# A transformer pair on eight cores: rounding step of the feed-forward weights, order of the last four head projections, and order of the front of the feed-forward stage

### What does this kernel compute?

```python
x = x + _L0_xattn_ref(_layernorm(x), ctx, ctx, L0_xattn_W_q, W_k, W_v, W_o)   # 16 heads of 64, causal, 77 keys
x = x + _L0_ffn_ref(_layernorm(x), w1, b1, w2, b2)                            # h = gelu(x @ w1 + b1); h @ w2 + b2
x = x + _L1_xattn_ref(_layernorm(x), ctx, w_q, w_kv, w_proj, w_rel)           # 16 heads of 16, relative bias
x = x + _L1_ffn_ref(_layernorm(x), gamma, beta, mu, scale, w1, b1, w2, b2)    # soft mixture of 16 experts
```

### What was edited?

It does four things. The four pieces of feed-forward weights are rounded by ScalarE in steps 9 to 12. VectorE splits pieces 0 and 1 in steps 10 and 11, piece 2 after the statistics of batch 0, and piece 3 in the feed-forward stage, after `mu_unit`; TensorE waits for two pieces before the first hidden tile and for four before the first tile of the second product. The last four pairs of heads are projected first for batch 0 and then for batch 1. At the front of the feed-forward stage 15 transposes of the identity (`stay_warm`) are left out, and the sums of squares, keys, values, transposes and first hidden tiles stand in another order, with the rounding of `mu` two hidden tiles later. SyncE's part is untouched.

```diff
-            def project(t):
+            def project(t, batches):
                 pe.wait_ge(ot_lo, t + 1)
                 pe.wait_ge(wo_ready, t * PIECES // HP + 1)
-                for b in range(B):
+                for b in batches:
...
-                    if t == HP - 1 and b < B - 1:
-                        last.then_inc(proj_done, 1)
-                last.then_inc(proj_done, 1)
+                if t < GROUP or t == HP - 1:
+                    last.then_inc(proj_done, 1)
...
-            for s in range(STEPS):
+            for s in range(LAG_P + GROUP):
...
-                    project(s - LAG_P)
+                    project(s - LAG_P, range(B))
                 if here(s - LAG_V):
                     weigh_values(s - LAG_V)
+
+            for t in range(LAG_P + GROUP - LAG_V, HP):
+                weigh_values(t)
+            for b in range(B):
+                for t in range(GROUP, HP):
+                    project(t, (b,))
...
-                if 0 <= s - 10 < 4:
-                    round_ffn(s - 10)
+                if 0 <= s - 9 < 4:
+                    round_ffn(s - 9)
...
-                if 0 <= s - 10 < 4:
+                if 0 <= s - 10 < 2:
                     split_ffn(s - 10)
...
-                dve.wait_ge(proj_done, HP + b)
+                dve.wait_ge(proj_done, GROUP + b + 1)
                 x = st.x[:, b, :, :].rearrange("p q e -> p (q e)")
                 nc.vector.tensor_tensor(x, p_bank[b][:, :], x, ALU.add).then_inc(x_done, 1)
                 ln.statistics(dve, b, 1, x_done, b + 1)
+                if b == 0:
+                    split_ffn(2)
+                    ln.at(1).normalise(dve, 0)
...
                 if t == 0 and f == 0:
-                    pe.wait_ge(st.ffn_ready, 4)
+                    pe.wait_ge(st.ffn_ready, 2)
...
             def down(t):
                 pe.wait_ge(hid_lo, t + 1)
                 if t == 0:
+                    pe.wait_ge(st.ffn_ready, 4)
...
+            sum_mu()
             layer1_keys()
+            transpose_x(0)
             layer1_values()
-            sum_mu()
-            for f in range(B):
-                stay_warm(nc, st, h_bank[3], 5)
-                transpose_x(f)
-            stay_warm(nc, st, h_bank[1], 5)
-            for f in range(B):
-                for t in range(2):
-                    up(t, f)
+            up(0, 0)
+            transpose_x(1)
+            up(1, 0)
+            for t in range(2):
+                up(t, 1)
             spread_mu()
...
+            nc.scalar.activation(st.spare[:, 0:1], st.half[:, 0:1], ACT.Gelu)
             act.wait_ge(key_psum, 1)
...
-            act.wait_ge(val_psum, 1)
-            nc.scalar.copy(st.val1[0][0:SK, :, :], ...).then_inc(val_hi, 1)
-
-            nc.scalar.activation(st.spare[:, 0:1], st.half[:, 0:1], ACT.Gelu)
             for f in range(B):
                 act.wait_ge(xt_psum, f + 1)
...
+                if f == 0:
+                    act.wait_ge(val_psum, 1)
+                    nc.scalar.copy(st.val1[0][0:SK, :, :], ...).then_inc(val_hi, 1)
             act.wait_ge(b_in, 32)
...
-                if t == 0:
+                if t == 2:
                     act.wait_ge(mu_ready, 1)
                     nc.scalar.copy(st.mu[0][:, :, :], st.mu_unit[:, :, :]).then_inc(mu_ready, 1)
...
-            ln.normalise(dve, 0)
             dve.wait_ge(mu_psum, 1)
             nc.vector.tensor_copy(st.mu_sum[:, :], o_bank[2][:, 0:EC]).then_inc(mu_step, 1)
-            ln.normalise(dve, 1)
             layer1_keys()
             transposed_x(0)
+            ln.normalise(dve, 1)
+            layer1_values()
             transposed_x(1)
-            layer1_values()
             invert_mu()
             normalise_mu()
+            st.split_ffn(3)
             for t in range(FC):
```

More of the change, by code:

```diff
@@ L618, in split_ffn @@
                 nc.vector.tensor_tensor(ffn_part(1, i), ffn_raw(i), fp32_of(ffn_part(0, i)), ALU.subtract).then_inc(st.ffn_ready, 1)
+            st.split_ffn = split_ffn
             def transposed_x():
@@ L1742, in round_next @@
                 nc.scalar.copy((st.att1_wq, st.att1_wo)[i][0][:, :, :], next_raw(i)).then_inc(st.att1_hi, 1)
+            nc.scalar.activation(st.spare[:, 0:1], st.half[:, 0:1], ACT.Gelu)
             act.wait_ge(key_psum, 1)
             nc.scalar.mul(st.key1[0][:, :, :, :], o_bank[0][:, 0:DC * BK].rearrange("p (c b k) -> p c b k", c=DC, b=B), DK1 ** -0.5).then_inc(key_hi, 1)
-            act.wait_ge(val_psum, 1)
-            nc.scalar.copy(st.val1[0][0:SK, :, :], o_bank[1][0:SK, :].rearrange("p (b n) -> p b n", b=B)).then_inc(val_hi, 1)
-            nc.scalar.activation(st.spare[:, 0:1], st.half[:, 0:1], ACT.Gelu)
             for f in range(B):
@@ L1752, in _ @@
                 nc.scalar.copy(xT[0][:, :, f * N:(f + 1) * N], h_bank[2 + f][:, :].rearrange("p (c n) -> p c n", c=DC)).then_inc(xt_hi, 1)
+                if f == 0:
+                    act.wait_ge(val_psum, 1)
+                    nc.scalar.copy(st.val1[0][0:SK, :, :], o_bank[1][0:SK, :].rearrange("p (b n) -> p b n", b=B)).then_inc(val_hi, 1)
             act.wait_ge(b_in, 32)
```

### What did one profiled run look like?

How to read it: one execution, slowest core, us unless ns; L and a number is a source line. 1 busy time by engine, 2 the same in 40 slices (tenths; PEclk the granted TensorE clock), 3 DMA queues, 4 the chain that set the end, 5 groups by cost and what they waited for, 6 DMA issues and landing times.

```text
span 174.7 us, 3209 instructions; the slowest of 8 cores (170.9 to 174.7 us)
## 1 busy us (share of the span) xinstructions
PE 153.6 (88%) x1109; PEld 134.9 (77%) x1109; DVE 112.4 (64%) x260; ACT 98.0 (56%) x277; POOL 81.0 (46%) x140
## 2 busy tenths in 40 slices
PE   0969998998999999999989993997999999888892
PEld 0958767676879999999878993986887789676671
DVE  0377178899997159986417643467999569686242
ACT  2214389998993196364469620169899433458500
POOL 1041047998751000060869996598597704400000
PEclk9995799999999999999999999699999999999998
DMA  5794022000290000051111202881200000000003
GB/s 136 184 309 136 8 48 87 4 0 2 49 420 15 4 0 0 16 149 41 33 35 37 49 0 61 182 255 41 69 0 0 4 0 0 0 6 0 2 4 120
DMA packets 13238, 10.93 MB, mean 63 GB/s; under 512 B 6795, under 2 KB 11989, under 8 KB 13093
## 3 DMA queue, kind: packets, MB, share of 16 engines
q1 hardware_dynamic: 12677, 10.59, 21.0%
q10 hardware_dynamic: 544, 0.13, 0.3%
HBM read 9.42 MB, written 0.52 MB: 57 GB/s over the span
## 4 chain that ended last, share of the span: by engine, by line
PE 41%; ACT 16%; DVE 15%; POOL 14%; issue 7%; DMA 4%; SPq 1%; DVEq 0%; ACTq 0%
ACT att_ex L1394 6%; PE att_p_bank L489 4%; ACT att_ex L556 4%; DMA all_x<-in_x 4%; POOL all_keys_hi L1872 3%; POOL all_keys_lo L1872 3%; PE att_s_bank L435 2%; ACT moe_ex L934 2%; DVE ffn_w_w_lo L618 2%; PE att_o_bank L473 2%; PE ffn_h_bank L1700 2%; PE att_o_bank L1343 2%; PE att_q_bank L418 2%; POOL all_bias_rows L1861 2%; PE att_o_bank L475 2%
## 5 line engine op out<-in xcount | busy, mean ns | idle before, releaser
L245 POOL TENSOR_SCALAR all_var_eps<-all_mean_var 128x2 f32<-128x2 f32 x8 | 2.1, 267 | 36.9 <-DVE all_mean_var L240 36.7
L556 ACT ACTIVATE att_ex<-att_s_bank,att_mx 128x77 f32<-128x77 f32 x64 | 14.8, 350 | 1.6 <-DVE att_mx L630 1.6
L741 POOL TENSOR_TENSOR att_prob<-att_ex,att_rinv 128x256 f32<-128x256 f32 x16 | 10.7, 667 | 10.5 <-DVE att_rinv L641 10.4
L1556 POOL TENSOR_TENSOR att_prob<-att_ex,att_rinv 128x256 f32<-128x256 f32 x16 | 9.9, 618 | 4.8 <-DVE att_rinv L1468 4.8
L435 PE MATMUL att_s_bank<-att_keys,att_qT 128*128 128x154 f32 x64 | 11.5, 305 | 0.0
L1820 DVE TENSOR_TENSOR ffn_hT_lo<-ffn_h_bank,ffn_hT_hi 128x512 fp32r<-128x512 f32 x8 | 5.5, 686 | 9.3 <-ACT ffn_hT_hi L1760 9.3
L236 DVE BATCH_NORM_STATS2 all_stats<-all_x 128x6 f32<-128x256 f32 x16 | 6.0, 418 | 8.4 <-DMA all_x<-in_x 8.2
L630 DVE TENSOR_REDUCE att_mx<-att_s_bank 128x4 f32<-128x308 f32 x16 | 6.9, 466 | 4.4 <-PE att_s_bank L435 4.4
L1714 PE MATMUL ffn_o_bank<-ffn_w_w_hi,ffn_hT_hi 128*128 128x256 f32 x32 | 9.0, 283 | 0.7 <-DVE ffn_hT_lo L1820 0.7
L489 PE MATMUL att_p_bank<-att_wo_hi,att_oT_hi 128*128 128x256 f32 x32 | 9.6, 299 | 0.1
L635 DVE TENSOR_REDUCE att_rsum<-att_ex 128x4 f32<-128x308 f32 x16 | 7.5, 471 | 3.0 <-ACT att_ex L556 2.7
(11 more groups left out here) (386 smaller groups left out, 579.4 us busy)
## 6 DMA issues: line engine op xcount, KB each, us to landing
all_raw<-in_L_ffn_w SPq DMA_DIRECT2D x3, 1024.0 KB, 7.8
all_raw<-in_L_xattn_W_q SPq DMA_DIRECT2D x1, 1024.0 KB, 10.0
all_raw<-in_L_xattn_W_o SPq DMA_DIRECT2D x1, 1024.0 KB, 12.2
all_raw<-in_L_ffn_w SPq DMA_DIRECT2D x2, 512.0 KB
all_x<-in_x SPq DMA_DIRECT2D x2, 256.0 KB, 6.6
all_xn<-in_L_xattn_w_kv SPq DMA_DIRECT2D x1, 512.0 KB, 4.6
out<-moe_y SPq DMA_DIRECT2D x4, 128.0 KB, 1.8
all_mu_raw<-in_L_ffn_mu SPq DMA_DIRECT2D x1, 256.0 KB, 4.9
```

The lines of the kernel that those rows point to most:

```text
L556: last = nc.scalar.activation(ex[n % RING][:, r, :], s_bank[n % 2][:, r * SK:(r + 1) * SK], ACT.Exp, bias=mx[n % 2][:, r:r + 1])
L741: nc.gpsimd.tensor_tensor(main, e[:, :, :, 0:MAIN], w.to_broadcast([P, NC, 2, MAIN]), ALU.mult).then_inc(p_ready, 1)
L1556: nc.gpsimd.tensor_tensor(main, e[:, :, 0:MAIN].rearrange("p (i h) k -> p i h k", i=2), w.to_broadcast([P, 4, MAIN]).rearrange("p (i h) k ...
```

### How long did it take before?

| | before |
|---|---|
| time, median of 3 | 175.9 us (175.58 to 176.82) |
| profiled execution, its own time | 176.61 us |
| span of its slowest core | 174.7 us (others 170.9 and up) |
| PE busy | 153.6 us, 88% |
| DVE busy | 112.4 us, 64% |
| ACT busy | 98.0 us, 56% |
| POOL busy | 81.0 us, 46% |
| chain that ended last | PE 41%, ACT 16%, DVE 15%, POOL 14%, issue 7%, DMA 4% |
| granted TensorE clock, mean of that core | 0.968 |

### What happened to the run time?

The edit cost 2.3% of the run time.

The changed kernel takes 180.15 us (median; 179.47 at the lowest) against 176.28 us of the kernel before: a ratio of 1.0231, with a 95% interval of 1.0186 to 1.0277. It is 3.9 us slower.

What follows compares the result with a forecast made beforehand. The prediction took GpSimd's chain from the b2 addition to the second attention's deviations as the bound. That addition starts at 87.3 instead of 83.61 us, the rest unchanged: 175.9 + 3.7 = 179.6 us, range 178.0 to 181.2.

Steps and rivals of the forecast that it cites:

- the mechanism of the prediction: SyncE, in order: last split ends near 83.0 us instead of 72.72, so b2 goes out near 84.3 instead of 75.31.
- GpSimd's chain bounds this stretch: From 83.6 us to the second attention's deviations at 106.98, the end waits for GpSimd, but for one rounding on ScalarE.
- the lower clock that the prediction named as its risk upwards: Feed-forward stage: TensorE standing still about 5 us may bring a lower clock that eats the slack of the hidden tiles.
- mu_unit 1.7 us earlier: Front of feed-forward stage: three groups of warm-up transposes leave TensorE's chain, about 1.7 us; mu_unit ends at 81.8.
- a gain at the end of the attention (0.7 us): Earlier rounding and per-batch projections save perhaps 0.7 us of waits for VectorE; second batch's transposed x gives about that back.
- b2 at 3.0 us to landing: Bias load before the b2 addition: issued near 84.3, landed 3.0 us later at 87.3, when the addition starts.
- The chain behind GpSimd's work unchanged: After the b2 addition starts, the GpSimd chain stays as it was, so the whole 3.7 us passes into the time.
- The rival, that the biases land in time and 1.7 us are gained: Biases land before mu_unit is ready, the 1.7 us gained stand, 174.2 us; chance of faster by over 1%: 0.04.

### Why was the prediction right, and where its steps missed?

**The main cause.** The kernel became 3.9 us slower because SyncE's stream is in order and waits for the fourth split of the feed-forward weights ahead of two weight loads and then the biases b1 and b2. The change moved that split behind mu_unit, so b2 was issued 9.9 us later and landed 5.5 us after the moment at which GpSimd had started to add it before. Two runs isolate it. With the bias loads put ahead of SyncE's wait, and the rest of the change kept, the kernel took 176.52 us against 176.34 us of the kernel before, a ratio of 1.0013 (0.9983 to 1.0043). With the fourth split alone moved in the kernel before, it took 181.74 us, a ratio of 1.0328 (1.0301 to 1.0355). This was the mechanism of the prediction, and its time of 179.6 us lies beside the measured 180.15 us.

**GpSimd's chain bounds this stretch: held.** The prediction said that from mu_unit on the end waits for GpSimd's work up to the deviations of the second attention, so that a late start of the b2 addition goes into the time. The start moved by 5.5 us and the end of that work by 5.4 us (medians of eight cores, counted from the start of `att_oT_lo` of head pair 4 in the first attention, as are the other such times below). TensorE stood for 6.3 us in the feed-forward stage of the slowest core, and its clock fell to 0.50 there, the 1.2 GHz level; this is the lower clock that the prediction named as its risk upwards. It cost nothing that the end of GpSimd's work shows: from the start of the b2 addition to the deviations of the second attention it took 23.3 us, and 23.4 us before.

**mu_unit 1.7 us earlier: too large, it was 0.8.** The prediction took 1.7 us of removed warm-up transposes as time off the chain, and let a gain at the end of the attention (0.7 us) and a wait for the second batch's transposed x cancel. In the trace the chain at the front of the feed-forward stage of the changed kernel runs through VectorE and GpSimd instead: statistics of batch 0, the addition of epsilon, the deviation, the normalised x, and only then x of batch 1. So x of batch 0 was added 2.9 us earlier (at 8.04 instead of 10.94), but x of batch 1 only 0.1 us earlier (12.42 instead of 12.54), though its projections were done at 9.47. These are the two additions on the slowest core of the kernel before, then of the changed one:

```profile
72.63 0.69 DVE L694 TENSOR_TENSOR all_x<-att_p_bank,all_x 128x512 f32<-128x512 f32 x1
...
74.24 0.66 DVE L694 TENSOR_TENSOR all_x<-att_p_bank,all_x 128x512 f32<-128x512 f32 x1
```

```profile
68.44 0.69 DVE L701 TENSOR_TENSOR all_x<-att_p_bank,all_x 128x512 f32<-128x512 f32 x1 [1.17 <-PE att_p_bank L489]
...
72.81 0.69 DVE L701 TENSOR_TENSOR all_x<-att_p_bank,all_x 128x512 f32<-128x512 f32 x1
```

The addition of epsilon, 0.22 us of work, took 1.10 us because the third split, placed beside it, ran on VectorE at that time. With that split moved away the addition took 0.22 us again, x of batch 1 was added 0.9 us earlier and mu_unit was ready 0.4 us earlier. The other 0.5 us of the shortfall were not isolated; the trace shows TensorE waiting 1.0 us in all for the low parts of the transposed x.

**b2 at 3.0 us to landing: too small, it took 3.7 on the slowest core.** The 3.0 us was the shortest of the eight cores of the kernel before, whose median was 3.25 us; in the changed kernel the median was 3.6 us. So about 0.25 us of the miss was a low reading, and 0.35 us a slower load. In the changed kernel b2 goes out 1.1 us after the first of two weight loads of 256 KB ends its issue, in the kernel before 2.2 us; with the biases ahead of these loads its median was 3.3 us. That the two loads slow it was not isolated. With mu_unit later than forecast, b2 was issued about 1.0 us later than forecast as well. Together the addition of b2 slipped by 5.5 us where the prediction had 3.7.

**The chain behind GpSimd's work unchanged: wrong by 1.5 us, the other way.** The prediction let the whole delay pass into the time. The kernel before paid for a low clock ahead of the second attention. Its TensorE stood for 2.7 us on every core, and then ran at a granted clock of 0.50. These are the stretches of its slowest core, then those of the changed kernel's, around the first transposes of the second attention (columns: stretch, busy of PE, PEld, DVE, ACT, POOL, granted clock, DMA share, GB/s):

```profile
109.00:110.00 1.00, 1.00 (x6) 1.00 (x7) 0.66 (x4) 0.01 (x1) 0.22 (x1) 0.50 1.22 277
110.00:111.00 1.00, 1.00 (x6) 1.00 (x5) 0.40 (x1) 0.57 (x1) 0.71 (x1) 0.50 0.35 67
111.00:112.00 1.00, 1.00 (x7) 1.00 (x6) 1.00 (x4) 0.00 (x0) 0.00 (x0) 0.50 0.64 148
```

```profile
113.00:114.00 1.00, 1.00 (x10) 1.00 (x11) 0.74 (x4) 0.39 (x1) 0.17 (x1) 1.00 1.17 268
114.00:115.00 1.00, 1.00 (x12) 0.89 (x9) 0.77 (x2) 0.20 (x1) 0.76 (x2) 1.00 0.92 194
```

```profile
109.74 2.89 PE L66 MATMUL att_s_bank<-all_ident 128*128 128x128 f32 x14
```

```profile
113.41 1.69 PE L66 MATMUL att_s_bank<-all_ident 128*128 128x128 f32 x14
```

The same 14 transposes take 2.89 us in the one and 1.69 us in the other. In the changed kernel the hidden tiles end 6.5 us later and GpSimd's work only 5.4 us later, so TensorE stands for 1.0 to 1.8 us and keeps its full clock, the 2.4 GHz level. That gives back 1.5 us. Twenty more warm-up transposes there made the kernel before take 175.02 us, a ratio of 0.9948 (0.9927 to 0.997), with the clock full on all cores. Twelve fewer in the changed kernel raised its ratio to the kernel before from 1.0231 to 1.0353: three cores lost the clock and with it 1.3 to 1.5 us; on the slowest of them b2 had also landed late. The Trainium skill says in "TensorE: Matmul & The Clock Gate", section "What's actually happening", that a gate sets the array's rate by how busy it has been, 1.2 GHz when idle and 2.4 GHz when busy; the rows agree, with a granted clock of 0.50 and 1.00.

**The sum.** Forecast: 3.7 us. Measured: 5.5 us at the start of the b2 addition, less 1.5 us of clock, 4.0 us at the first queries of the second attention and 3.9 us in the time. That the forecast came so close is in part luck, two errors that offset each other: a start of the addition placed 1.8 us too early and a recovery of 1.5 us that was not seen.

**The rival, that the biases land in time and 1.7 us are gained: refuted as a forecast of this change, and too good even when granted.** It gave 174.2 us. With the biases issued ahead of the wait the time was equal to the kernel before's. The 0.8 us gained at mu_unit was spent on the next instruction, since the fourth split on VectorE ran beside the addition of b2 on GpSimd, which took 3.47 us instead of 2.57. With the third and fourth splits taken from beside GpSimd's work as well, that addition took 2.57 us again and the kernel 176.02 us, a ratio of 0.9932 (0.99 to 0.9964): in this arrangement the change gains 0.7%, with the low clock ahead of the second attention still paid on seven of eight cores.

### What carries over to other kernels?

When an instruction that many streams count is moved later, list every waiter of its semaphore, and in each waiting stream all that stands behind the wait: here two small loads that did not depend on the moved split stood behind one that did. Put loads with early consumers ahead of a wait that only concerns later ones. A stretch that gets longer elsewhere can shorten an idle time behind which TensorE ran at the low clock; the shortest wait that lost the clock here was 2.0 us, so look at the granted clock behind waits of that length before calling the rest unchanged.

### What did the runs show of the hardware?

A subtraction on VectorE with both inputs in SBUF, 128x1024, held up GpSimd instructions that started beside it: the 128x2 addition took 1.10 us instead of 0.22, and ended 0.08 us after the split, and the 128x512 addition took 2.21 us instead of 1.29. The lengths fit a delay until the split ends: the larger addition lost 0.92 us, and 1.05 us of the split were left when it started. With the splits moved away both took their short times again (0.22 us, and 2.57 us for the two halves of the larger one). The Trainium skill says in "SBUF — State Buffer", section "Who interferes with whom": a VectorE instruction with two SBUF inputs contends with a GpSimd instruction that reads SBUF, and the order of issue decides which of them is blocked. These runs agree, with 0.88 and 0.92 us lost by the GpSimd instruction that started 0.17 us after the split.

The wait behind which TensorE's clock fell was not the same on all cores. After 2.7 us it fell on all eight cores of the kernel before, but on seven of eight with the biases issued ahead of SyncE's wait, and again on seven of eight with the third and fourth splits moved as well. With twelve fewer warm-up transposes in the changed kernel it stayed full after waits of 2.2 to 2.8 us and fell after 3.0 and 3.1. With the third split moved, one core lost it after 2.1 us, and with the fourth split alone moved, one lost it after 2.0 us. Up to 1.8 us, no core lost it.
